# Gate rows broadcast straight from SBUF, one transfer a pair of experts, with a new order of the pieces

## What was changed

`load_gates` no longer stores the gates to DRAM. For each pair one transfer reads two partitions of `gates_t` in SBUF, each of them 64 times through a step of zero, and writes 128 partitions. The weight loads wait for a later gather, the subtraction on the first expert weights is done in two halves, the store of batch 1 is queued ahead of the last batch's gate loads, and the pieces stand in another order on all engines (shown in part).

```diff
-            sp.wait_ge(gathered[2][TILES - 1], 16)
+            sp.wait_ge(gathered[3][1], 16)
             sp.dma_start(rows_raw[:, :], rows_bc.to_broadcast([PARTS, 2 * H])).then_inc(bc_in, 16)
...
             def load_gates(b):
                 sp.wait_ge(gates_t_made, b + 1)
-                sp.dma_start(gate_rows[b], gates_t[b % 2][0:E, :]).then_inc(gate_rows_out, 16)
-                sp.wait_ge(gate_rows_out, 16 * (b + 1))
                 for pair in range(SPREAD if b == 0 else 0, PAIRS):
                     if b > 0:
                         sp.wait_ge(gated_made, (b - 1) * PAIRS + pair + 1)
-                    for a in range(2):
-                        sp.dma_start(gate_bc[pair][a * H:(a + 1) * H, :], gate_rows[b, 2 * pair + a:2 * pair + a + 1, :].to_broadcast([H, SEQ])
-                                     ).then_inc(gate_in[pair], 16)
+                    rows = gates_t[b % 2][2 * pair:2 * pair + 2, :].unsqueeze(1).to_broadcast([2, H, SEQ])
+                    sp.dma_start(gate_bc[pair], rows).then_inc(gate_in[pair], 16)
...
             load_gates(2)
+            store(1)
             load_gates(3)
             store(0)
             store(2)
-            store(1)
             store(3)
...
             def up(b, pair):
                 n = b * PAIRS + pair
                 pe.wait_ge(gated_made, n + 1)
+                if b == 0 and pair % (PAIRS // 2) == 0:
+                    pe.wait_ge(w1_made, 2 * (pair // (PAIRS // 2) + 1))
...
-                    dve.wait_ge(gate_in[pair], 32 * gates_loaded(b, pair))
+                    dve.wait_ge(gate_in[pair], 16 * gates_loaded(b, pair))
...
-            def rotate_weights():
+            def rotate_weights(part):
                 dve.wait_ge(last_in, 16 * 2)
                 dve.wait_ge(w1_in, 16)
+                some = slice(part * PAIRS // 2, (part + 1) * PAIRS // 2)
                 for a in range(2):
                     rows = slice(a * H, a * H + ONE)
-                    nc.vector.tensor_tensor(w1_sb[rows, :, :].rearrange("p e f -> p (e f)"),
-                                            w1_sb[rows, :, :].rearrange("p e f -> p (e f)"), last_sb[rows, 0:PAIRS * F],
+                    nc.vector.tensor_tensor(w1_sb[rows, some, :], w1_sb[rows, some, :],
+                                            last_sb[rows, 0:PAIRS * F].rearrange("p (e f) -> p e f", e=PAIRS)[:, some, :],
                                             ALU.subtract).then_inc(w1_made, 1)
...
             pe.wait_ge(spread_made, 1)
             pe.wait_ge(h0_saved, BATCHES)
             spread_gates()
+            pe.wait_ge(f2_read, 2)
+            pe.wait_ge(s_max_made, 2)
+            up(0, 0)
             pe.wait_ge(hv_made, 2)
             pe.wait_ge(fold_made, 1)
             pe.wait_ge(ffn_in, 16)
             begin_down(0)
             pe.wait_ge(att_made, 1)
             attend(1)
-            pe.wait_ge(w1_made, 2)
-            pe.wait_ge(f2_read, 2)
-            pe.wait_ge(s_max_made, 2)
-            up(0, 0)
             up(0, 1)
             up(0, 2)
+            up(0, 3)
             down(0, 0)
             down(0, 1)
             down(0, 2)
-            turn_z1(2)
-            up(0, 3)
+            down(0, 3)
...
```

More of the change, by code:

```diff
@@ L196, in tower @@
                              "fold_ps", "out_made")]
-        gate_rows_out = sem("gate_rows_out")
         gate_in = [sem(f"gate_in{pair}") for pair in range(PAIRS)]
         out_stored = [sem(f"out_stored{b}") for b in range(BATCHES)]
-        gate_rows = nc.dram_tensor("gate_rows", (BATCHES, E, SEQ), f32, kind="Internal").ap()
         block = ctx.enter_context(nc.Block())
@@ L314, in _ @@
             gather(1, 2)
+            gather(1, 3)
             gather(2, 0)
-            gather(1, 3)
             gather(2, 1)
-            gather(2, 3)
-            gather(3, 1)
             pool.wait_ge(const_made, 3)
@@ L322, in _ @@
             gather(2, 2)
+            gather(2, 3)
             gather(3, 0)
+            gather(3, 1)
             gather(3, 2)
             gather(3, 3)
+            inverse_deviation(0, 1)
+            inverse_deviation(1, 0)
+            rotate_gate()
             pool.wait_ge(bc_in, 16)
             add_beta(0)
-            rotate_gate()
-            inverse_deviation(1, 0)
-            inverse_deviation(0, 1)
             inverse_deviation(0, 2)
+            add_beta(1)
             inverse_deviation(1, 1)
-            add_beta(1)
             inverse_deviation(0, 3)
@@ L336, in _ @@
             add_beta(2)
+            add_beta(3)
             inverse_deviation(1, 3)
-            add_beta(3)
             inverse_deviation(2, 0)
@@ L431, in _ @@
             copy_last_rows(1)
+            copy_score_weights()
             copy_windows(2, 0)
-            copy_score_weights()
             copy_z1(0)
@@ L436, in _ @@
             copy_convolution(1)
+            save_h0(1)
             copy_windows(2, 2)
@@ L439, in _ @@
             copy_windows(2, 3)
-            save_h0(1)
             copy_windows(3, 0)
@@ L444, in _ @@
             copy_windows(3, 2)
+            save_h0(2)
             copy_windows(3, 3)
-            save_h0(2)
+            copy_z2(0)
             copy_last_rows(3)
-            copy_z2(0)
             copy_z1(1)
@@ L455, in _ @@
             hide(0, 0)
+            hide(0, 1)
             exp_negative_part(1)
-            hide(0, 1)
+            copy_z1(2)
             hide(0, 2)
-            copy_z1(2)
             hide(0, 3)
@@ L462, in _ @@
             hide(0, 4)
+            exp_gap(1)
             hide(0, 5)
-            exp_gap(1)
             hide(0, 6)
+            copy_gates(1)
             exps(2)
-            copy_gates(1)
             hide(0, 7)
             exp_negative_part(2)
+            hide(1, 0)
             empty_down(0)
-            hide(1, 0)
             copy_z1(3)
             hide(1, 1)
+            hide(1, 2)
             copy_z2(2)
-            hide(1, 2)
             hide(1, 3)
-            hide(1, 4)
             exp_gap(2)
             exps(3)
+            hide(1, 4)
             copy_gates(2)
@@ L482, in _ @@
             hide(1, 6)
+            exp_negative_part(3)
             hide(1, 7)
-            exp_negative_part(3)
+            empty_down(1)
             hide(2, 0)
             hide(2, 1)
+            hide(2, 2)
             copy_z2(3)
-            hide(2, 2)
-            empty_down(1)
             exp_gap(3)
@@ L496, in _ @@
             hide(2, 7)
+            empty_down(2)
             hide(3, 0)
             hide(3, 1)
-            empty_down(2)
             hide(3, 2)
@@ L664, in _ @@
             turn_tile(0, 0)
+            turn_tile(0, 1)
             keep_clock(1)
-            turn_tile(0, 1)
+            turn_tile(0, 2)
             weigh_edges()
-            turn_tile(0, 2)
             turn_tile(0, 3)
+            keep_clock(1)
             turn_tile(1, 0)
@@ L688, in _ @@
             turn_tile(2, 3)
+            turn_convolution(1)
             pe.wait_ge(s_max_made, 1)
             attend(0)
-            turn_convolution(1)
             turn_tile(3, 0)
+            keep_clock(2)
             turn_tile(3, 1)
-            keep_clock(1)
+            convolve(2, range(FULL + 1))
             turn_tile(3, 2)
-            convolve(2, range(FULL + 1))
+            turn_convolution(2)
             turn_tile(3, 3)
-            turn_convolution(2)
-            keep_clock(2)
             keep_clock(2)
@@ L715, in _ @@
             keep_clock(4)
+            turn_z1(2)
             pe.wait_ge(spread_made, 1)
@@ L741, in _ @@
             up(0, 5)
+            up(0, 6)
             pe.wait_ge(logits_made, 2)
@@ L745, in _ @@
             project(2)
-            up(0, 6)
             up(0, 7)
-            down(0, 3)
-            down(0, 4)
             pe.wait_ge(f2_read, 3)
             turn_gates(1)
+            down(0, 4)
+            down(0, 5)
+            down(0, 6)
+            pe.wait_ge(hv_made, 3)
+            turn_z1(3)
             pe.wait_ge(s_max_made, 3)
             attend(2)
[L754 to L757, removed]
             down(0, 7)
@@ L760, in _ @@
             up(1, 1)
+            up(1, 2)
             begin_down(1)
-            down(1, 0)
-            down(1, 1)
             pe.wait_ge(att_made, 3)
@@ L767, in _ @@
             turn_z2(2)
-            up(1, 2)
             up(1, 3)
@@ L777, in _ @@
             up(1, 5)
-            up(1, 6)
+            down(1, 0)
+            down(1, 1)
             down(1, 2)
@@ L784, in _ @@
             attend(3)
+            up(1, 6)
             up(1, 7)
@@ L791, in _ @@
             up(2, 1)
+            up(2, 2)
             pe.wait_ge(hv_made, 4)
             turn_z2(3)
-            up(2, 2)
+            pe.wait_ge(att_made, 4)
+            fold_experts(1)
             up(2, 3)
@@ L802, in _ @@
             down(2, 2)
-            pe.wait_ge(att_made, 4)
-            fold_experts(1)
+            down(2, 3)
             pe.wait_ge(logits_made, 4)
@@ L809, in _ @@
             up(2, 7)
```

(59 more changed lines are left out.)

## The program it belongs to

```python
h = einsum('btkh,ohk->bto', emb[clip(x[..., None] + offsets)], W) + b      # window of 9 embedding rows
h = h + elu(softmax(leaky_relu(f1[:, :, None] + f2[:, None, :])) @ (norm(h) @ attn_W))
x = norm(h)
topk_vals, topk_idx = top_k(x @ gate_w + gate_b, 2)
topk_w = softmax(topk_vals)
e = relu(einsum('bsh,ehf->bsef', x, w1) + b1)                              # all 16 experts
e = einsum('bsef,efh->bseh', e, w2) + b2
y = x + sum_k topk_w[k] * e[topk_idx[k]]
h = h + norm(y) * gamma + beta
```

## The kernel as it stood

| | |
|---|---|
| median time | 158.99 us |
| profiled execution, its time | 158.73 us |
| its span in the trace | 156.9 us |
| TensorE busy | 134.3 us, 86% |
| VectorE busy | 101.8 us, 65% |
| ScalarE busy | 62.0 us, 40% |
| GpSimd busy | 41.7 us, 27% |
| chain that ended last, by engine | PE 43%, DMA 18%, issue 17%, POOL 12%, DVE 5% |
| mean granted TensorE clock | 0.971 |

### Its profile

How to read it: one execution, slowest core, us unless ns; L and a number is a source line. 1 busy time by engine, 2 the same in 40 slices (tenths; PEclk the granted TensorE clock), 3 DMA queues, 4 the chain that set the end, 5 groups by cost and what they waited for, 6 DMA issues and landing times.

```text
span 156.9 us, 2446 instructions
## 1 busy us (share of the span) xinstructions
PE 134.3 (86%) x795; PEld 76.2 (49%) x795; DVE 101.8 (65%) x378; ACT 62.0 (40%) x132; POOL 41.7 (27%) x53
## 2 busy tenths in 40 slices
PE   0998894799999999999979699999899898899720
PEld 0985562588767562473912366572345222322320
DVE  3987566647989889969654978957967114620342
ACT  2114353043533226656326065442762625651500
POOL 4877785001620002220000400001930700000370
PEclk9999999699999999999999999999999999999975
DMA  4577847950000156000046600026620046600011
GB/s 104 119 221 219 233 146 198 312 215 4 0 0 0 58 170 183 5 2 0 13 138 206 191 0 0 8 59 200 205 78 0 8 130 206 215 22 0 0 59 46
DMA packets 7904, 15.58 MB, mean 99 GB/s; under 512 B 1732, under 2 KB 2500, under 8 KB 7876
## 3 DMA queue, kind: packets, MB, share of 16 engines
q1 hardware_dynamic: 6416, 10.51, 21.5%
q0 software_dynamic: 1280, 4.72, 10.4%
q10 hardware_dynamic: 196, 0.21, 0.5%
HBM read 14.77 MB, written 0.66 MB: 98 GB/s over the span
## 4 chain that ended last, share of the span: by engine, by line
PE 43%; DMA 18%; issue 17%; POOL 12%; DVE 5%; ACT 2%; SPq 1%; DVEq 0%; POOLq 0%
PE bank L638 10%; PE bank L650 8%; DMA win<-gate_rows 8%; POOL win L264 8%; PE bank L567 5%; DMA win<-in_emb,window_at 5%; PE bank L600 5%; DMA gate_rows<-gates_t 3%; POOL ln_rstd L271 3%; PE bank L549 2%; PE bank L643 2%; DVE gated L1019 2%; PE bank L616 2%; DMA out<-y_out 1%; PE bank L657 1%
## 5 line engine op out<-in xcount | busy, mean ns | idle before, releaser
L416 ACT ACTIVATE hidden<-bank 128x512 f32<-128x512 f32 x64 | 34.3, 600 | 33.8 <-PE bank L638 29.1
L638 PE MATMUL bank<-gated,w_sb 64*128 64x512 f32 x128 | 34.8, 626 | 3.8 <-DVE gated L1019 2.7
L271 POOL TENSOR_TENSOR ln_rstd<-ln_var,minus_half 128x4 f32<-128x4 f32 x12 | 13.5, 1123 | 90.9 <-DVE ln_var L918 90.9
L1019 DVE TENSOR_TENSOR gated<-win,z_t 128x512 f32<-128x512 f32 x30 | 20.5, 700 | 15.0 <-DMA win<-gate_rows 14.9
L650 PE MATMUL bank<-hidden,ffn_raw 128*64 128x512 f32 x128 | 29.7, 600 | 0.0
L638 PEld LDWEIGHTS bank<-gated,w_sb 64*128 64x128 f32 x128 | 11.8, 185 | 17.8 <-DVE gated L1019 10.5
L264 POOL DMA_INDIRECT win<-in_emb,window_at x16 | 16.8, 1051 | 5.7 <-issue 4.5
L650 PEld LDWEIGHTS bank<-hidden,ffn_raw 128*64 128x64 f32 x128 | 8.3, 136 | 19.0 <-issue 13.0
L600 PEld LDWEIGHTS bank<-hv,probs 128*128 128x128 f32 x128 | 14.6, 192 | 1.4 <-issue 1.4
L600 PE MATMUL bank<-hv,probs 128*128 128x65 f32 x128 | 15.0, 275 | 0.2
L549 PE MATMUL bank<-ident,win 128*128 128x128 f32 x64 | 10.4, 289 | 4.7 <-DMA win<-in_emb,window_at 4.6
(11 more groups left out here) (121 smaller groups left out, 176.6 us busy)
## 6 DMA issues: line engine op xcount, KB each, us to landing
win<-gate_rows SPq DMA_DIRECT2D x60, 128.0 KB, 3.0
ffn_raw<-in_ffn_cols SPq DMA_DIRECT2D x1, 544.0 KB, 10.9
last_sb<-in_last_rows SPq DMA_DIRECT2D x2, 260.0 KB, 6.7
w_sb<-in_w SPq DMA_DIRECT2D x1, 512.0 KB, 9.9
out<-y_out SPq DMA_DIRECT2D x4, 128.0 KB, 2.0
win<-in_emb,window_at POOLq DMA_INDIRECT x16, 4.0
turned_raw<-in_turned_small ACTq DMA_DIRECT2D x1, 176.5 KB, 3.5
conv_w<-in_conv_chunks SPq DMA_DIRECT2D x1, 160.0 KB, 2.8
```

Source lines behind the costliest of these rows:

```text
L271: pool.tensor_tensor(t["rstd"][:, :], t["var"][:, :], minus_half[:, :], ALU.pow).then_inc(rstd_made[n], 1)
L416: act.activation(hidden[:, 2 * (n % HIDDEN_PAIRS) + a, :], up_banks[2 * (n % 2) + a][:, :], ACT.Relu).then_inc(hidden_made, 1)
L638: nc.tensor.matmul(up_banks[2 * (n % 2) + a][:, :], w1_sb[half, pair, :], gated[half, pair, :], start=True, stop=True).then_inc(up_ps, 1)
L1019: nc.vector.tensor_tensor(gated[:, pair, :], gate_rows_now, z2_t[b % 2][:, :], ALU.mult).then_inc(gated_made, 1)
```

## Forecast, written ahead of the run

TensorE bounds the kernel only while gate rows arrive quickly; two-engine gate transfers were expected to slow it. Gates at 50.8 us, six pairs 39, gap 3, 24 pairs 155, end 18.9 give 267, plus 1.8: 268 us, range 152 to 300.

## On the chip

The kernel now needs 138.6% more time.

The kernel takes 377.59 us (377.17 to 379.09). The kernel before took 158.42 to 166.57 us in the four executions beside it. The ratio is 2.386, 95% interval 2.371 to 2.401, and it leaves out the executions of the kernel before that fell in a slower state of the chip. The prediction said slower, 268 us, with a range up to 300.

A forecast was written before the change was run, and what follows sets the result against it.

The forecast's parts named there:

- the outermost size decides the engines: New gate transfers: source's outermost dimension is 2, so two of sixteen DMA engines work; trusted at two in three.
- the price of a pair, 6.5 us: Gate loads: 262 KB a pair over two engines at 20.3 GB/s each, 6.5 us against 1.25 us before.
- one conditional sentence: Gate loads: if the two engines hinder each other at one source, time near the top of the range or above.
- The rest of the sum: The forecast's timeline from batch 0's gates at 50.8 us to the end of the span at 267 us.
- The first gates: Start of the timeline: batch 0's gates are ready at 50.8 us.
- the gap before batch 1's gates: Between batches: batch 1's gates come behind batch 0's last up product, about 3 us, estimated from the order.
- the end: From the last gated product to the end of the span: 18.9 us, as before the change.
- Six pairs: Batch 0's gate loads: six pairs take 39 us, until 90 us.
- 24 pairs: Gate loads after batch 1's gates are ready: 24 pairs take 155 us, until 248 us.
- The other side, 153 us: Whole kernel: sixteen engines work, the 1.57 us trip goes, waits shrink, giving 153 us; faster by over 2%: 0.28.

## Looking back

### Why the prediction was wrong in size and right in direction

**The main cause.** The changed kernel is slow because each gate transfer reads two neighbouring SBUF partitions 64 times each, and those two partitions share one outlet: together they give about 27 GB/s. The thirty pairs of experts take 305 us (64.6 and 240.4), 10.2 us a pair on average and 9.63 over the last ten (27.2 GB/s). Before, the eight pairs of the last batch were issued in 10.03 us, 1.25 us each. The pairs follow one another, and the kernel takes 377.6 us instead of 159. Moving only the second source row 4 partitions away gave 230.4 us, and 65 away 232.6 us; 32 away, 378.7 us. With the old loads put back and everything else as changed, the kernel took 154.65 us.

**Right: the outermost size decides the engines.** The prediction said that a transfer whose source begins with a dimension of 2 uses two of the sixteen DMA engines. The changed kernel shows a DMA share of 0.12 during the loads, 1.9 engines; with the same SBUF source but one partition a transfer, so that the first size over 1 is 64, the share is 0.86. The Trainium skill, "DMA: Bandwidth & Descriptors", section "Why a DMA increments its semaphore by 16 and not by 1", states that rule, and the trace agrees.

**Wrong: the price of a pair, 6.5 us.** This is the step that failed. It divided 262 KB by two engines at the 20.3 GB/s that an engine averaged before, over sources in DRAM, and put the source's own limit only in one conditional sentence, with no number. Both halves were off. An engine does 25.2 GB/s when nothing hinders it: with a DRAM source and the outermost size 2 a pair took 5.20 us and the kernel 239.2 us. The 20.3 was not lowered by gaps in the window it came from, since a shorter stretch inside the old loads gives 186 GB/s at a share of 0.58, 20.0 GB/s an engine:

```profile
126.00:136.00 10.00, 8.49 (x36) 2.26 (x32) 3.90 (x6) 5.22 (x11) 0.00 (x0) 1.00 0.58 186
```

Why sixteen engines on the old loads move less each than two engines on the new shape was not tried and stays open. The larger error is the source: it gives about 27 GB/s to all who ask, and a pair took 10.2 us, not 6.5. Of the 223 us between 154.65 (old loads, new order) and 377.6, 76 to 85 come from having two engines (230.4 to 239.2 us) and the rest, 138 to 147, from both of them reading behind one outlet. The split depends on the order of the steps: the outlet alone, with fourteen engines busy, costs 177.6 us (332.2), and going down to two engines then adds 45. The range ended at 300, since it was drawn around the engine count and not around the source. The prediction did say that if the two engines hinder each other at one source, the time lies near the top or above. That is what happened: the mechanism was named there, and its price was missing.

**The source would have been enough alone.** With about fourteen engines busy and one partition a transfer the kernel still took 332.2 us: 27.2 GB/s by the median issue of 128 KB, at a DMA share of 0.86. Busy engines and the same slow stream.

**The rest of the sum held.** The first gates were put at 50.8 us and came at 46.4; the gap before batch 1's gates at 3 us, measured 8; the end at 18.9 us, measured 16.4. These errors nearly cancel. Six pairs were put at 39 us and took 64.6, 24 pairs at 155 us and took 240.4: together 111 us too little, where the whole miss is 110.

**The other side, 153 us, needed the wrong thing.** It supposed that sixteen engines would make the direct route fast. They did not (332.2 us). What it said of the rest was borne out in direction: the new order and the later weight loads, together with the old loads, take 0.971 of the time before (0.959 to 0.982), with TensorE busy 15.37 us of the stretch from 16 to 32 us, where it had been 11.94. That the 154.65 us measured so lie near its 153 is luck, since this kernel keeps the trip through DRAM that the 153 had taken out.

**TensorE's clock is no cause.** Its granted clock fell to 0.54 to 0.68 after 49 us, and a matmul of the `up` products took 1043 ns on average instead of 626. But these matmuls wait 144 us for gated products, every one of the thirty gated products waits for its transfer (246.8 us), and DMA is 72% of the chain, TensorE 10%. This is read from the trace; no run changed the clock by itself.

### What to carry to other kernels

Price a broadcast from SBUF by its source before its destination: every copy is a new read (with the 60 loads of 128 KB from DRAM the kernel before read 14.77 MB from HBM, the changed kernel 6.91 MB, and the difference is those 60 loads), and two neighbouring partitions gave only about 27 GB/s here. Going through DRAM, the last batch took 14.0 us from the issue of the store (123.99) to the last gated product (138.0), 1.57 us of it for the trip. Straight from SBUF the eight pairs of the last batch took 76.3 us (283.14 to 359.45). Then look at the outermost size of both sides, which sets how many DMA engines take part. A high DMA share does not show a fast transfer and a low one does not name the brake: read share and GB/s together (0.86 with 32 GB/s was the source's limit; 0.15 with 56 GB/s was two engines at 25.2 GB/s each and a part of a store), and when a change mixes a new transfer with a new order, time the order with the old transfer.

### What the runs showed of the hardware

- Source partitions 1 or 32 apart share about 27 GB/s; 4 or 65 apart they don't, and two engines then do 50.4 GB/s. The Trainium skill, "SBUF — State Buffer", section "Door 1: The DMA port swizzle", puts groups of four partitions, and those 32 above them, behind one port, with 27.2 GB/s a port. The runs agree in the grouping, as far as these four distances show it, for a source read again and again. In the rate they nearly agree: 27.2 GB/s over the last ten pairs of the changed kernel, 26.2 over the last 24, and 27.2 for the median issue that reads one partition; but 31.3 GB/s over nine pairs of the kernel with one partition a transfer, which run across several groups.
- Two engines do 25.2 GB/s each with 2 KB rows, the same from DRAM as from SBUF (5.20 us a pair in both).
- In the changed kernel the pairs of the last batch come alternately about 10.5 and 8.5 us after the one before. The shorter wait is that of the odd pair, the second of two that read in one group of four partitions, as with one partition a transfer. With the two rows 4 apart, in two groups, the pairs come evenly, 5.2 us each. That points to an overlap at the change of group, but no run isolated it.
